# Second mixture of experts with a turned up product and a last stage on three engines

## The edit

The product up of the second mixture is made turned: W1's pieces are the stationary side and the turned rows the moving one, so that the hidden values come out turned. The four turns `HT` and their copy are gone. The bias is then one value for a partition, which gelu adds; it comes from a table turned once ahead of the loop (`TB`). VectorE copies the expert's W1 into one of two buffers two tiles ahead, so TensorE reads it without a register, and copies the four biases. The numbers of the result rows are kept as integers in a table for all tiles, which the indirect DMA reads itself; GpSimd's steps are unrolled. The place of a result changes from `k*4096 + b*128 + t` to `t*64 + 2*b + k`, so a group of results is one load in which each partition reads 4 KB in one piece. In the last stage ScalarE multiplies the first results by their weights, GpSimd adds them, VectorE adds the second results and takes the statistics, GpSimd makes scale and shift, and ScalarE normalises.

```diff
+        TB = BankUse(DQ.after, ["b1T"], 1)
-        TILE_ORDER = [(2, "HT", 0), (0, "T", 3), (3, "Y", -1), (1, "H", 2)]
-        F1 = Skewed(DQ.after, TILE_ORDER, 5, -1, TILES)
+        TILE_ORDER = [(3, "Y", -1), (0, "T", 2), (1, "H0", 1), (2, "H1", 1)]
+        F1 = Skewed(TB.after, TILE_ORDER, 4, -1, TILES)
...
+        def picks_landed(engine, g):
+            if g % 4 < 2:
+                engine.wait_ge(all_picked_ready[g % 4], 16 * (g // 4 + 1))
+            else:
+                engine.wait_ge(tile_loaded[g % 4 - 2], 16 * (TILES // UNROLL) + 16 * (g // 4 + 1))
+        def group_picks(g):
+            return all_picked[g // 4][:, g % 4 * 2 * GROUP:(g % 4 + 1) * 2 * GROUP, :]
+        def group_of(tensor, g):
+            return tensor[:, g * GROUP:(g + 1) * GROUP, :]
...
@@ sync @@
-                    sp.dma_start(t_b1[:].rearrange("p e n -> p (e n)"), L1_ffn_b1.rearrange("(a e) n -> a (e n)", a=1)
-                                 .broadcast_to([128, E * HID])).then_inc(t_biases_loaded, 16)
+                    sp.dma_start(f_b1[:], L1_ffn_b1.rearrange("e (c p) -> (e c) p", p=128)).then_inc(t_biases_loaded, 16)
...
@@ gpsimd @@
             def store_rows(s):
-                if s.start >= UNROLL:
-                    pool.wait_ge(tile_stored[s.parity], s.halved(16))
                 taken(pool, F1, "Y", s)
-                nc.gpsimd.tensor_tensor(pool_waits[:, s.parity:s.parity + 1], ones[0:1, 0:1], ones[0:1, 0:1], ALU.mult)
-                nc.gpsimd.tensor_copy(t_row[:, s.parity:s.parity + 1], tile_rows[:, s.some(1)]).then_inc(t_row_ready, 1)
-                pool.wait_ge(t_row_ready, s.times(1, 1))
-                nc.gpsimd.tensor_tensor(pool_waits[:, UNROLL + s.parity:UNROLL + s.parity + 1], ones[0:1, 0:1], ones[0:1, 0:1], ALU.mult)
-                nc.gpsimd.indirect_dma_start(results_of, bass.IndirectOffsetOnAxis(ap=t_row[:, s.parity:s.parity + 1], axis=0),
+                pool.wait_ge(t_index_kept, s.times(1, 1))
+                nc.gpsimd.tensor_tensor(tile_waits[:, s.some(1)], ones[0:1, 0:1], ones[0:1, 0:1], ALU.mult)
+                nc.gpsimd.indirect_dma_start(results_of, bass.IndirectOffsetOnAxis(ap=tile_rows[:, s.some(1)], axis=0),
                                              t_out[:, s.parity, :], None).then_inc(tile_stored[s.parity], 16)
...
-            F1.run(pool, tile_step)
+            F1.run_straight(pool, tile_step)
+            def add_first(g):
+                pool.wait_ge(gated, g + 1)
+                nc.gpsimd.tensor_tensor(group_of(X, g), group_of(X, g), group_picks(g)[:, 0::2, :], ALU.add).then_inc(first_added, 1)
+            def group_rsqrt(g):
+                if g >= UNROLL:
+                    pool.wait_ge(f_done, g - UNROLL + 1)
+                pool.wait_ge(f_var_ready, g + 1)
+                mean, var = (f_mean_var[:, g % 2, :, n:n + 1].rearrange("p j a -> p (j a)") for n in range(2))
+                nc.gpsimd.tensor_tensor(f_var_eps[:, g % 2, :], var, eps5_group[:], ALU.add).then_inc(f_rstd_steps, 1)
+                pool.wait_ge(f_rstd_steps, 4 * g + 1)
+                nc.gpsimd.tensor_tensor(f_rstd[:, g % 2, :], f_var_eps[:, g % 2, :], minus_half[:, 0:GROUP], ALU.pow).then_inc(f_rstd_steps, 1)
+                pool.wait_ge(f_rstd_steps, 4 * g + 2)
+                nc.gpsimd.tensor_tensor(f_shift[:, g % 2, :], mean, f_rstd[:, g % 2, :], ALU.mult).then_inc(f_rstd_steps, 1)
+                pool.wait_ge(f_rstd_steps, 4 * g + 3)
+                nc.gpsimd.tensor_tensor(f_shift[:, g % 2, :], zero_group[:], f_shift[:, g % 2, :], ALU.subtract).then_inc(f_rstd_steps, 1)
+            for g in range(NGROUPS + 2):
+                if g < NGROUPS:
+                    add_first(g)
+                if g >= 2:
+                    group_rsqrt(g - 2)
...
@@ scalar @@
+            copy(TB, "b1T", 0, f_b1T[:], lambda b: b[:, 0:E * FCH])
             def t_gelu(s):
-                taken(act, F1, "H", s)
-                nc.scalar.activation(t_hidden[:, s.parity, :], t_hidden[:, s.parity, :], ACT.Gelu_apprx_tanh).then_inc(t_hidden_ready, 1)
+                act.wait_ge(tile_bias_ready, s.times(1, 1))
+                if s.start >= UNROLL:
+                    read(act, F1, "Y", Seq(s.start - UNROLL, s.reg))
+                for half in range(2):
+                    b = read(act, F1, f"H{half}", s)
+                    for c in range(2 * half, 2 * half + 2):
+                        done = nc.scalar.activation(t_hiddenT[:, s.parity, c, :], b[:, c % 2 * T:(c % 2 + 1) * T],
+                                                    ACT.Gelu_apprx_tanh, bias=tile_bias[:, s.parity, c:c + 1])
+                    drained(F1, f"H{half}", done)
...
+            def load_group(g):
+                landed = all_picked_ready[g % 4] if g % 4 < 2 else tile_loaded[g % 4 - 2]
+                act.dma_start(group_picks(g), results_of[0:2 * B * T, :].rearrange("(t r) n -> t r n", t=T)[:, 2 * GROUP * g:2 * GROUP * (g + 1), :])\
+                    .then_inc(landed, 16)
+            def gate_first(g):
+                picks_landed(act, g)
+                for j in range(GROUP):
+                    picks = group_picks(g)[:, 2 * j, :]
+                    done = nc.scalar.activation(picks, picks, ACT.Copy, scale=choice_w[:, g * GROUP + j, 0:1])
+                done.then_inc(gated, 1)
+            def group_normalise(g):
+                act.wait_ge(f_rstd_steps, 4 * g + 4)
+                for j in range(GROUP):
+                    x_j = X[:, g * GROUP + j, :]
+                    done = nc.scalar.activation(x_j, x_j, ACT.Identity, scale=f_rstd[:, g % 2, j:j + 1], bias=f_shift[:, g % 2, j:j + 1])
+                done.then_inc(f_done, 1)
+            for g in range(4):
+                load_group(g)
+            for g in range(NGROUPS + 3):
+                if g < NGROUPS:
+                    gate_first(g)
+                if 4 <= g + 4 < NGROUPS:
+                    load_group(g + 4)
+                if g >= 3:
+                    group_normalise(g - 3)
...
@@ vector @@
-            def t_biased(s, e):
-                b = read(dve, F1, "H", s)
-                drained(F1, "H", nc.vector.tensor_tensor(t_hidden[:, s.parity, :], b[:, :], t_b1[:, e, :], ALU.add))
-            def t_hidden_turned(s):
-                copy(F1, "HT", s, t_hiddenT[:, s.parity, :, :], lambda b: b[:, :].rearrange("p (c t) -> p c t", c=FCH))
+            def t_bias(s, e):
+                if s.start >= UNROLL:
+                    taken(dve, F1, "H1", Seq(s.start - UNROLL, s.reg))
+                nc.vector.tensor_tensor(tile_bias[:, s.parity, :], f_b1T_of[:, e, :], ones[:, 0:FCH], ALU.mult).then_inc(tile_bias_ready, 1)
+            def t_w1(s, e):
+                if s.start >= UNROLL:
+                    read(dve, F1, "H1", Seq(s.start - UNROLL, s.reg))
+                nc.vector.tensor_copy(tile_w1[:, s.parity, :], f_w1[:, e, :]).then_inc(tile_w1_ready, 1)
...
             def tile_step(h):
-                t_hidden_turned(h(0))
-                t_turned(h(3))
+                t_turned(h(2))
                 t_results(h(-1), experts.get((-1, h.start)))
-                t_biased(h(2), experts.get((2, h.start)))
+                t_bias(h(1), experts.get((1, h.start)))
+                t_w1(h(2), experts.get((2, h.start)))
...
+            def add_second(g):
+                dve.wait_ge(first_added, g + 1)
+                for j in range(GROUP):
+                    x_j = X[:, g * GROUP + j, :]
+                    done = nc.vector.scalar_tensor_tensor(x_j, group_picks(g)[:, 2 * j + 1, :], choice_w[:, g * GROUP + j, 1:2], x_j,
+                                                          ALU.mult, ALU.add)
+                done.then_inc(f_sums_and_stats, 1)
...
+            for g in range(NGROUPS + 1):
+                if g < NGROUPS:
+                    add_second(g)
+                if g >= 1:
+                    group_aggregate(g - 1)
+                if g < NGROUPS:
+                    group_stats(g)
...
@@ tensor @@
+            b = fill(pe, TB, "b1T", 0)
+            filled(TB, "b1T", turn(b[:, 0:E * FCH], f_b1[:], E * FCH))
-            def t_up(s, e):
-                b = fill(pe, F1, "H", s, ["T"])
-                filled(F1, "H", nc.tensor.matmul(b[:, :], t_inT[:, s.parity, :], f_w1[:, e, :], start=True, stop=True))
-            def t_hidden_turn(s):
-                pe.wait_ge(t_hidden_ready, s.times(1, 1))
-                b = fill(pe, F1, "HT", s)
-                for c in range(FCH):
-                    done = turn(b[:, c * T:(c + 1) * T], t_hidden[:, s.parity, c * 128:(c + 1) * 128], 128)
-                filled(F1, "HT", done)
+            def t_up(s):
+                pe.wait_ge(tile_w1_ready, s.times(1, 1))
+                for half in range(2):
+                    b = fill(pe, F1, f"H{half}", s, ["T"] if half == 0 else [])
+                    for c in range(2 * half, 2 * half + 2):
```

(157 more changed lines are left out.)

## The program it belongs to

```python
# x: 4096 tokens x 128;  W1: 8 x 128 x 512;  W2: 8 x 512 x 128
probs = softmax(x @ Wr + br)
w, idx = top_k(probs, 2);  w = w / sum(w)
for e in range(8):
    h = gelu(x @ W1[e] + b1[e])          # tanh form
    y[e] = h @ W2[e] + b2[e]
out = layernorm(x + sum_k w[k] * y[idx[k]], eps=1e-5)
```

## Where the time went without the edit

| what | value |
|---|---|
| time, median of 3 | 1812.43 us (1811.62 to 1814.4) |
| profiled execution: its time, its span | 1811.47 us, 1809.7 us |
| mean granted TensorE clock | 0.951 |
| busy over the span: PE, DVE, ACT, POOL | 1532.3, 1460.8, 1244.1, 1138.9 us |
| first product up of the 72 tiles, last result row issued | 1562.9 us, 1756.8 us |
| first weighted sum, start of the last normalising | 1763.2 us, 1801.9 us |

### Its profile

The page is one execution under the profiler, slowest core; times in us unless marked ns, Lnnn a source line. Parts: engine busy times, 40 slices in busy tenths (PEclk is TensorE's granted clock), DMA queues, the critical chain, the costliest instruction groups (busy, mean ns, idle before and its releaser), DMA issues.

```text
span 1809.7 us, 48585 instructions
## 1 busy us (share of the span) xinstructions
PE 1532.3 (85%) x13589; PEld 1217.4 (67%) x13590; DVE 1460.8 (81%) x4710; ACT 1244.1 (69%) x4793; POOL 1138.9 (63%) x2246
## 2 busy tenths in 40 slices
PE   2999999999992869888898898898898997589970
PEld 2888888888872746676676676676676675366650
DVE  1588888898885259999999999999999886566657
ACT  2777777777761359988988988988988885122210
POOL 3457777777774066677777777767767663366652
PEclk9999999999995889999999999999999997699995
DMA  5500000000001150000000000000000000111123
GB/s 176 111 12 15 14 17 17 17 17 17 16 9 52 29 153 16 15 17 12 16 15 12 16 14 13 16 14 13 16 14 13 13 8 7 42 49 49 50 62 116
DMA packets 76622, 58.62 MB, mean 32 GB/s; under 512 B 20928, under 2 KB 68192, under 8 KB 76256
## 3 DMA queue, kind: packets, MB, share of 16 engines
q1 hardware_dynamic: 55280, 33.11, 6.9%
q0 software_dynamic: 8448, 17.35, 4.2%
q10 hardware_dynamic: 12784, 6.94, 1.3%
HBM read 35.83 MB, written 19.44 MB: 31 GB/s over the span
## 4 chain that ended last, share of the span: by engine, by line
PE 19%; DVE 18%; issue 13%; POOL 8%; DMA 1%; ACT 1%; DVEq 0%; POOLq 0%; SPq 0%; ACTq 0%
PE bank L1883 5%; PE bank L2304 4%; PE bank L2292 3%; PE bank L2178 3%; DVE probs L1548 2%; POOL picked L726 2%; DVE summed L1462 2%; DVE x L1451 2%; DVE probs L1532 2%; DVE neg_top L1540 2%; POOL lists L790 2%; POOL d_rstd L714 1%; DVE neg_top L1555 1%; POOL staged_x L779 1%; DVE norm L1482 1%
## 5 line engine op out<-in xcount | busy, mean ns | idle before, releaser
L1017 ACT ACTIVATE probs<-probs,neg_top 128x130 f32<-128x130 f32 (+1 forms) x1024 | 398.5, 401 | 7.7 <-DVE neg_top L1555 3.8
L1883 PE MATMUL bank<-ident,probs 128*128 128x128 f32 x1624 | 252.8, 280 | 47.0 <-issue 19.6
L1883 PEld LDWEIGHTS bank<-ident,probs 128*128 128x128 f32 x1624 | 187.5, 143 | 72.9 <-issue 41.6
L907 ACT ACTIVATE probs<-bank,neg_top 128x128 f32<-128x128 f32 x512 | 181.8, 380 | 43.9 <-DVE neg_top L1177 43.9
L1017 ACT ACTIVATION_READ_ACCUMULATOR probs<-probs,neg_top 128x1 f32 x1024 | 204.2, 199 | 0.0
L1160 DVE COPY pT<-bank 128x512 f32<-128x512 f32 (+2 forms) x272 | 153.6, 565 | 36.4 <-PE bank L1883 35.5
L664 POOL TENSOR_TENSOR probs<-probs,inv_sum 128x512 f32<-128x512 f32 x128 | 135.1, 1065 | 36.1 <-DVE inv_sum L1186 35.3
L1136 ACT ACTIVATE o<-o 128x512 f32<-128x512 f32 x72 | 45.4, 630 | 148.2 <-DVE o L1792 148.2
L764 POOL TENSOR_TENSOR probs<-probs,inv_sum 128x512 f32<-128x512 f32 x128 | 131.0, 1045 | 25.5 <-DVE inv_sum L1567 25.5
L2104 PE MATMUL bank<-d_wkv,xT 128*128 128x512 f32 x256 | 135.9, 615 | 1.9 <-ACT oT L1042 1.5
L1160 DVE COPY oT<-bank 128x512 f32<-128x512 f32 x136 | 99.4, 731 | 36.0 <-PE bank L1883 27.8
(11 more groups left out here) (353 smaller groups left out, 4899.5 us busy)
## 6 DMA issues: line engine op xcount, KB each, us to landing
f_w<-in_L_ffn_W SPq DMA_DIRECT2D x32, 256.0 KB, 5.5
probs<-lists SPq DMA_DIRECT2D x72, 64.5 KB, 1.8
f_w<-results_of ACTq DMA_DIRECT2D x16, 256.0 KB, 3.9
ctx_in<-in_ctx SPq DMA_DIRECT2D x64, 48.0 KB
xin<-in_x SPq DMA_DIRECT2D x32, 64.0 KB, 1.8
rows_in<-t_b SPq DMA_DIRECT2D x1, 2048.0 KB, 13.4
xin<-X SPq DMA_DIRECT2D x32, 64.0 KB, 2.1
t_b<-in_L_ffn_b SPq DMA_DIRECT2D x1, 2048.0 KB
```

The source lines that it names most:

```text
L907: done = nc.scalar.activation(probs[:, g, k, 0:T], b[:, j * T:(j + 1) * T], ACT.Exp, bias=neg_top[:, g, k:k + 1], accum_out=row_sum[:, g, ...
L1017: done = nc.scalar.activation(probs[:, unit % 2, k, first:], sims[:, unit % 2, k, first:], ACT.Exp, bias=neg_top[:, unit, k:k + 1], accum_ ...
L1883: return nc.tensor.transpose(out, src, ident[0:k, 0:k])
```

## On the chip

The kernel now needs 1.7% less time.

The changed kernel takes 1782.78 us (median of 4 runs, 1777.35 to 1786.54), the one before 1812.03 us (1811.4 to 1814.4): ratio 0.9834, 95% interval 0.9805 to 0.9863. The profiled execution of the changed kernel took 1780.79 us, its span 1779.0 us.

A forecast was written before the change was run, and what follows sets the result against it. The prediction took TensorE to set the tile loop and VectorE, then GpSimd, the last stage: 1812.4 - 32 (loop) - 10 (last stage) + 0.5 (biases) = 1771 us, 8 in 10 between 1753 and 1790.

The forecast's parts named there:

- 32 us for the loop: Second mixture's 72 tiles: 2.25 us a tile instead of 2.7, 162 us in all, 32 us saved.
- first term, the turns: TensorE in the tile loop: dropping four turns saves about 0.5 us a tile; eight short up matmuls cost the same, 0.89 us.
- rounding up: Tile loop: TensorE alone would need some 2.2 us a tile; the forecast took 2.25.
- the 10 us forecast: Last stage, eight groups: GpSimd about 3.0 us each, 24 us plus some 6 filling and draining, against 40; 10 saved.
- The store allows no less than about 2.1 us a tile: Tile loop's store: issue 1.01, landing 2.28, sum and small steps about 0.8 us, over two buffers.
- VectorE and ScalarE are hidden behind TensorE: Tile loop: VectorE swaps two passes for weight and bias copies; ScalarE's four short gelus, about 1.2 us together, are hidden.
- Biases ahead of the loop, 0.5 us: Ahead of the tile loop: one new turn and copy of biases adds about 0.5 us.
- The way to the other side: Tile loop: VectorE's weight copies delay GpSimd's issue beyond 2.5 us; 3.0 us a tile, ending near 1822 us; slower: chance 0.03.

## Afterwards

### Why the time fell by 29 us and not by 41

The main cause of the outcome: the time fell by 1.66% (ratio 0.9834), from 1812.03 to 1782.78 us, because the tile loop fell from 204.3 to 186.0 us and the last stage from 50.5 to 40.5. The tile loop fell because TensorE's pass of two tiles went from about 5.33 to 4.90 us: without the four turns a tile is 0.26 us shorter, and the pause at the head of a pass, in which TensorE reads the experts' numbers, grew by 0.09 us.

The forecast had 32 us for the loop and got 18.3. Its first term, the turns, was 0.24 us a tile too large, 17 us over 72 tiles; the longer pauses took 3 us; and its own rounding up (from 2.2 to 2.25 us a tile) and the start and end of the loop gave some 6 us back. The last stage gave the 10 us forecast. That the profiled execution also reached the loop 2.45 us earlier was luck and no part of the change.

More was there to be had. With the reading taken out of TensorE in both kernels (one run of each), the old form's loop needs 196.7 us and the new one's 162.8, 34 us apart.

- **The four turns drop, worth about 0.5 us a tile, and the product up costs the same: this term failed.** The turns' slot was 0.43 us, and the products beside it grew: down from 0.90 to 0.99 us, up from 0.86 to 0.94, by the starts of their matmuls. A tile without a pause went from 2.30 to 2.04 us, 0.26 us. So 0.17 of the 0.43 us went to the products that stayed. What lengthens them was not tried.
- **2.25 us a tile, 32 us saved: measured 2.45 and 18.3 us.** The forecast took the old mean of 2.7 and subtracted, as if the pauses in it stayed or shrank with fewer numbers to read. They grew, from 0.73 to 0.82 us a pass, although the reading in them went from 0.94 us on average (five numbers) to 0.55 (two). By the records less of it is covered now: the last matmul that TensorE has to do beside it takes 0.11 us and starts 0.05 us after the reading begins, where before it took 0.43 us and started 0.2 us after. That is read from the traces and was not tried by itself. Taking the numbers out of TensorE's loop shortened the changed kernel's tile loop by 23.2 us, but the old one's by only 7.5, since VectorE held the old one (steps of 2.93 us were left, and VectorE's own reading of five numbers took 0.89 us of each pass). The difference of 15.7 us is what the reading kept back. Where the numbers are read decides: TensorE written out straight takes 171.6 us, with one number at the head of the pass and one in its middle 178.2, with both at the head 186.0.
- **The store allows no less than about 2.1 us a tile: the sum was wrong.** It added the issue of 1.01 us and the landing of 2.28 over two buffers, but the landing is counted from the issue's start: the last issue began at 1736.15 us and the loads that wait for it at 1738.47, 2.32 us later. From the start of VectorE's write of a result (1640.08 us) to its issue (1641.05) are 0.97 us, so two buffers allow about (0.97 + 2.32)/2 = 1.65 us, an estimate. The store was not what held the loop: without numbers it ran at 2.10 us a tile, and no run came near enough to 1.65 us to try the bound.
- **VectorE and ScalarE are hidden behind TensorE: right in the main.** VectorE waited 92.8 us of 165 for the turned tile; the four gelus of 1.14 us ended before they were needed. Yet with VectorE's copy of the biases put first in its step, one run's loop was 5.7 us shorter, which the forecast had no term for. TensorE's reading then began earlier beside the matmuls; why is open.
- **The last stage, GpSimd about 3.0 us a group and 10 us saved: right.** It was 3.03 us and 10.0 us; alone on the old kernel the new last stage took 40.4 us against 50.5. Inside it two sizes were off and cancel: the addition took 1.26 us where 1.07 was assumed, and the three small steps 0.20 us each where the sum left 0.3.
- **Biases ahead of the loop, 0.5 us: not seen.** TensorE turned them at 1552.77 us, ahead of its wait of 2.35 us for the first tile's rows. What the forecast had no term for: ScalarE's table load of 1.28 us for gelu, done by 1558.07 us before, now starts at 1558.22 us, behind the wait for the first product up, and the first gelu comes after it.
- **The way to the other side, weight copies that hold up GpSimd's issue, did not happen.** The copy took 0.43 us and met only a small step, not the issue, which stayed at 1.00 us. (By its own terms, 3.0 us a tile is 54 us more than 2.25, so this way would have ended near 1825 us, not 1822.)

### What to carry to other kernels

When work leaves the busiest engine, subtract it from a step without pauses and list the pauses apart: here a pause at the loop's head took 0.41 us a tile and did not shrink with the work. On the engine that sets the time, read a number in the middle of a loop pass, or write the loop out straight; at the head of a pass little covered it here. An issue and its landing overlap, so a round through a DMA is counted from the issue's start.

### What the runs showed of the hardware

With two numbers read into registers right after a loop's jump TensorE paused 0.82 us a pass, with one 0.55; in the middle of a pass a reading cost nothing visible, and the same loop without reading lost 0.11 us a pass in all. The reading itself was recorded with 0.30 us for one number, 0.55 us for two (0.68 us with the biases copied first), and 0.60 or 1.28 us in turn for five.

The Trainium skill, page "Advanced Engine Details and Errata", section "Control Flow Timing", gives about 108 ns for a compare and branch. The traces differ by engine: in the loop without numbers it is recorded with 208 ns on TensorE's queue, 56 ns on VectorE's and 45 ns on ScalarE's, and there the measurement decides. Of TensorE's 208 ns only part showed as lost time, 0.11 us a pass.

VectorE's sums with two inputs in SBUF wait for GpSimd's additions. The first four of the changed kernel's last stage took 3.14 us while GpSimd added three groups, the next four, with GpSimd idle, 1.12 us:

```profile
1743.62 3.75 POOL L860 TENSOR_TENSOR X<-X,f_w 128x512 f32<-128x512 f32 x3 [6.49 <-ACT f_w L1195]
...
1744.91 3.14 DVE L1902 SCALAR_TENSOR_TENSOR X<-f_w,choice_w,X 128x128 f32<-128x128 f32 x4 [9.19 <-POOL X L860]
...
1748.87 1.12 DVE L1902 SCALAR_TENSOR_TENSOR X<-f_w,choice_w,X 128x128 f32<-128x128 f32 x4
```

The reverse is seen in the tile loop: GpSimd's small step takes 0.44 us where it starts 0.03 us behind VectorE's copy of weights and ends with it, and 0.18 us where it starts first. The copy that starts 0.05 us behind the small step keeps its 0.43 us.

```profile
1643.42 0.18 POOL L846 TENSOR_TENSOR x<-ones 1x1 f32<-1x1 f32 x1 [0.47 <-DVE v L1867]
...
1643.47 0.43 DVE L1860 COPY o<-f_w 128x512 f32 x1
...
1645.32 0.43 DVE L1860 COPY o<-f_w 128x512 f32 x1
1645.35 0.44 POOL L846 TENSOR_TENSOR x<-ones 1x1 f32<-1x1 f32 x1 [0.36 <-DVE v L1867]
```

The Trainium skill, page "SBUF — State Buffer", section "Who interferes with whom", says that the two engines share one pair of ports, which is locked by one of them at a time: a VectorE instruction with two SBUF inputs contends with a GpSimd instruction that reads SBUF, and a copy in a two-port mode contends with GpSimd, the first to issue holding the pair for its whole instruction. The sums at 3.14 instead of 1.12 us and the small step at 0.44 instead of 0.18 us agree with it; a delay of the copy that came second does not show here.
